# Pair products on one core: three fields loaded twice instead of four, and seven fields loaded by GpSimd in two parts, 14 pairs ahead

**Profile.** How to read it: one execution, slowest core, us unless ns; L and a number is a source line. 1 busy time by engine, 2 the same in 40 slices (tenths; PEclk the granted TensorE clock), 3 DMA queues, 4 the chain that set the end, 5 groups by cost and what they waited for, 6 DMA issues and landing times.

```text
span 815.3 us, 9328 instructions
## 1 busy us (share of the span) xinstructions
PE 767.5 (94%) x3312; PEld 622.6 (76%) x3312; DVE 688.6 (84%) x587; ACT 163.3 (20%) x409; POOL 266.1 (33%) x379
## 2 busy tenths in 40 slices
PE   6999999999999979979989888999999999999993
PEld 4888888888888768768767666778888888888882
DVE  3999999899998868868768787899999998999893
ACT  5322222212221111202212122131221222212200
POOL 6643333323332231313313333242332333323310
PEclk9999999999999999989999999999999999999997
DMA  8999999999999999999999999999999999999997
GB/s 342 428 430 426 427 429 427 429 427 428 427 427 428 430 426 425 428 427 411 410 419 395 415 407 373 371 381 423 409 431 428 417 426 428 410 430 431 426 418 288
DMA packets 43678, 337.47 MB, mean 414 GB/s; under 512 B 4848, under 2 KB 4848, under 8 KB 25200
## 3 DMA queue, kind: packets, MB, share of 16 engines
q1 hardware_dynamic: 31392, 299.64, 87.5%
q10 hardware_dynamic: 12240, 37.23, 11.8%
HBM read 47.45 MB, written 289.41 MB: 413 GB/s over the span
## 4 chain that ended last, share of the span: by engine, by line
PE 61%; DMA 29%; DVE 5%; issue 2%; POOL 1%; SPq 0%; ACT 0%; DVEq 0%; POOLq 0%
DMA out_dram<-pages 28%; PE prod_ps L305 20%; PE prod_ps L307 20%; PE prod_ps L306 20%; DVE pages L409 5%; DMA pages<-x_dram 1%; POOL x_lo L269 1%; DVE x_lo L376 1%; DVE pages L414 0%; SPq L223 0%; SPq L213 0%; POOL w_lo L261 0%; ACT x_hi L345 0%; DVEq L170 0%; POOLq L260 0%
## 5 line engine op out<-in xcount | busy, mean ns | idle before, releaser
L409 DVE TENSOR_TENSOR pages<-prod_ps,pages 128x1024 f32<-128x1024 f32 x550 | 648.2, 1216 | 87.7 <-DMA out_dram<-pages 60.4
L305 PE MATMUL prod_ps<-x_hi,w_hi 128*128 128x512 f32 x1104 | 436.2, 395 | 35.0 <-DVE pages L409 21.0
L306 PE MATMUL prod_ps<-x_lo,w_hi 128*128 128x512 f32 x1104 | 432.8, 392 | 0.0
L307 PE MATMUL prod_ps<-x_hi,w_lo 128*128 128x512 f32 x1104 | 432.3, 392 | 0.0
L261 POOL TENSOR_TENSOR w_lo<-w_sb,w_hi 128x128 fp32r<-128x128 f32 x276 | 131.6, 477 | 490.8 <-ACT w_hi L332 485.4
L305 PEld LDWEIGHTS prod_ps<-x_hi,w_hi 128*128 128x128 f32 x1104 | 208.7, 189 | 93.8 <-issue 26.3
L307 PEld LDWEIGHTS prod_ps<-x_hi,w_lo 128*128 128x128 f32 x1104 | 208.9, 189 | 44.2
L306 PEld LDWEIGHTS prod_ps<-x_lo,w_hi 128*128 128x128 f32 x1104 | 209.1, 189 | 41.5
L332 ACT CAST w_hi<-w_sb 128x128 fp32r<-128x128 f32 x276 | 82.2, 299 | 596.1 <-PE prod_ps L307 587.0
L269 POOL TENSOR_TENSOR x_lo<-pages,x_hi 128x512 fp32r<-128x512 f32 x99 | 136.0, 1375 | 32.6 <-ACT x_hi L345 29.5
L345 ACT CAST x_hi<-pages 128x512 fp32r<-128x512 f32 x132 | 81.8, 622 | 29.1 <-PE prod_ps L307 14.4
## 6 DMA issues: line engine op xcount, KB each, us to landing
out_dram<-pages SPq DMA_DIRECT2D x117, 2048.0 KB, 19.2
out_dram<-pages SPq DMA_DIRECT2D x82, 512.0 KB, 12.6
pages<-x_dram ACTq DMA_DIRECT2D x19, 1024.0 KB, 11.8
w_sb<-w_dram ACTq DMA_DIRECT2D x66, 256.0 KB, 9.8
pages<-x_dram SPq DMA_DIRECT2D x8, 1024.0 KB, 15.2
pages<-x_dram SPq DMA_DIRECT2D x4, 256.0 KB, 4.1
out_dram<-pages SPq DMA_DIRECT2D x4, 256.0 KB, 9.5
w_sb<-w_dram SPq DMA_DIRECT2D x3, 256.0 KB, 5.5
```

What stands on the lines that cost most here:

```text
L305: nc.tensor.matmul(prods[:, cols(b)], hi[:], x_hi[g % X_SLOTS][:], start=True, stop=False)
L306: nc.tensor.matmul(prods[:, cols(b)], hi[:], x_lo[g % X_SLOTS][:], start=False, stop=False)
L307: nc.tensor.matmul(prods[:, cols(b)], lo[:], x_hi[g % X_SLOTS][:], start=False, stop=True).then_inc(prod_ready, 1)
L409: nc.vector.tensor_tensor(page[k][:, half], prod_ps[q % 2][:, half], src[:, half], ALU.mult).then_inc(piece_done, 1)
```

**Timings so far.**

- median of 3 runs: 818.37 us (817.9 to 818.5)
- profiled execution: 817.19 us, span 815.3 us
- TensorE busy: 767.5 us (94%)
- VectorE busy: 688.6 us (84%)
- ScalarE busy: 163.3 us (20%)
- GpSimd busy: 266.1 us (33%)
- DMA: 337.47 MB, mean 414 GB/s over the span
- mean granted TensorE clock: 0.988
- stores of couples / single halves: 117 / 82

**Task.**

```python
r_x = random.normal((2048, 24, 128), float32)          # scaled and shifted slightly
W = random.normal((276, 128, 128), float32) / sqrt(128)

pairs = np.array(list(itertools.combinations(range(F), 2)), dtype=np.int32)
pi, pj = (pairs[:, 0], pairs[:, 1])
xi = x[:, pi, :]
xj = x[:, pj, :]
p = jnp.einsum('bpe,pef->bpf', xi, W) * xj
```

**Change tried.** TWICE goes from 4 to 3, so field 3 joins the fields between. Seven fields (15 down to 9: with TWICE at 3 they are those of the longer rows in the first part) are loaded by GpSimd, each in two transfers of partitions (126 and 2; for field 15 108 and 20). The plan asks for them 14 pairs ahead of their row instead of 7, and GpSimd issues what the plan asks of pair q - 3 at pair q, behind that step's w_lo. The scratch space for GpSimd's transfers goes from 256 to 512. The other fields and the weights stay with ScalarE.

```diff
--- before.py
+++ after.py
@@ -9,7 +9,7 @@
 HALF = 1024
 PAGES = 24
 
-TWICE = 4
+TWICE = 3
 EARLY = 8
 
 LATE = 6
@@ -23,11 +23,20 @@
 
 X_AHEAD_EARLY = 28
 X_AHEAD = 7
+X_AHEAD_POOL = 14
 
 ENOUGH_FREE = 8
 
 RESTED = 6
 SINGLE_AT_END = 6
+
+
+
+POOL_FIELDS = (15, 14, 13, 12, 11, 10, 9)
+POOL_FIRST_PART, POOL_PART = 108, 126
+POOL_ROW = 4096
+
+POOL_BEHIND = 3
 
 COUPLE, LOW, HIGH = range(3)
 
@@ -73,7 +82,7 @@
         loads[0] += [(fields - 2, 1), (fields - 3, 1), (fields - 1, 1)]
         known = set(loads[0])
         for r, (i, _, nth) in enumerate(rows):
-            ahead = X_AHEAD_EARLY if r < EARLY - 1 + TWICE else X_AHEAD
+            ahead = X_AHEAD_EARLY if r < EARLY - 1 + TWICE else X_AHEAD_POOL if i in POOL_FIELDS else X_AHEAD
             if (i, nth) not in known:
                 loads[max(0, self.first[r] - ahead)].append((i, nth))
                 known.add((i, nth))
@@ -152,7 +161,10 @@
 
     def loaded(self, f, nth):
 
-        return 16 * (nth - (f == self.rows[0][0]))
+        return 16 * (nth - (f == self.rows[0][0]) + (f in POOL_FIELDS))
+
+    def by_pool(self, f, nth):
+        return f in POOL_FIELDS and nth == 1
 
 
 def pair_products_kernel(nc, x, w, out):
@@ -269,6 +281,17 @@
                 nc.gpsimd.tensor_tensor(x_lo[g % X_SLOTS][:], page[k][:, cols(b)],
                                         x_hi[g % X_SLOTS][:].bitcast(f32), ALU.subtract).then_inc(x_split, 1)
 
+            def load_x(f, nth):
+                k = plan.field_page[f, nth]
+                for part, kk, count in plan.load_after[f, nth]:
+                    pool.wait_ge(sent(part, kk), 16 * count)
+                if plan.load_freed[f, nth]:
+
+                    pool.wait_ge(piece_done, HALVES * plan.load_freed[f, nth])
+                cut = POOL_FIRST_PART if f == POOL_FIELDS[0] else POOL_PART
+                for rows in (slice(0, cut), slice(cut, P)):
+                    pool.dma_start(page[k][rows], x[f, rows], max_dma_last_dim=POOL_ROW).then_inc(x_loaded[f], 16)
+
             split_x(0, 0)
             for q in range(SPLIT_SLOTS - 1):
                 split_w(q)
@@ -277,6 +300,10 @@
             for q in range(PAIRS):
                 if q + SPLIT_SLOTS - 1 < PAIRS:
                     split_w(q + SPLIT_SLOTS - 1)
+                if q > POOL_BEHIND:
+                    for f, nth in plan.loads[q - POOL_BEHIND]:
+                        if plan.by_pool(f, nth):
+                            load_x(f, nth)
                 r = plan.row_of[q]
                 if r + 1 < ROWS:
                     early = max(plan.first[r], plan.last[r] - 1)
@@ -354,7 +381,8 @@
                     round_w(q + SPLIT_SLOTS - 1)
                 if q:
                     for f, nth in plan.loads[q]:
-                        load_x(f, nth)
+                        if not plan.by_pool(f, nth):
+                            load_x(f, nth)
                 c = q // W_CHUNK + W_SLOTS
                 if q % W_CHUNK == 1 and c < CHUNKS:
                     load_w(c)
@@ -420,7 +448,7 @@
     import concourse.bacc as bacc
     from concourse.bass_utils import run_bass_kernel_spmd
 
-    nc = bacc.Bacc("TRN2", target_bir_lowering=False, num_devices=1, dynamic_dma_scratch_size=256)
+    nc = bacc.Bacc("TRN2", target_bir_lowering=False, num_devices=1, dynamic_dma_scratch_size=512)
     x, w = np.asarray(r_x), np.asarray(L0_rec_W)
     fields = x.shape[1]
     place = {pair: n for n, pair in enumerate((i, j) for i in range(fields) for j in range(i + 1, fields))}
```

**Estimate beforehand.** Transfers were taken to set the pace in the first part, TensorE in the second. Removed load, extra pairs and earlier loading 0 us, pages +2, singles +1, shorter waits -2: +1 us, 819 us, range 809 to 829 us.

**Outcome.** Change in run time: -1.0%.

The changed kernel takes 809.61 us, median of 4 runs (808.79 to 810.65), against 818.13 us for the kernel before beside it. The ratio is 0.9897, interval 0.988 to 0.9915: about 1% faster.

A forecast was written before the change was run, and what follows sets the result against it.

The forecast's parts named there:

- Loading seven fields 14 pairs ahead moves bytes inside a stretch whose total is fixed by the DMA: 0 us.: First part, where transfers set the pace: asking for seven field loads earlier leaves the DMA's total unchanged, 0 us.
- The removed load falls where TensorE sets the pace, 0 us.: Second part: one 1 MB load less saves 2.5 us of DMA, but TensorE sets the pace there, so 0 us.
- One page less for products, and more singles, +3 us.: Fullest point, about eight pairs: 3 of 24 pages left for products instead of 4, +2 us; more pairs stored singly, +1 us.
- the three more pairs ahead of the last part: First part: three more pairs, with only their own 1.1 MB each to move, cost about the same as in the second, 0 us.
- VectorE's 27.5 us of waiting: Near 450 to 500 us, few pages free: VectorE was said to wait 27.5 us for stores to leave their pages.
- ScalarE's 7.2 us and TensorE's 8.1 us of waiting may shrink as GpSimd issues, -2 us.: ScalarE's waiting for a page and TensorE's behind the weight remainder may shrink as GpSimd issues part of the loads, -2 us.
- The rival in the prediction, 812 us: 400 to 550 us: ScalarE free for weights, rested pages; a third of TensorE's lost time returns; faster by over 0.2%: 0.40.

**Why the prediction was wrong.**

I forecast 819 us, no clear gain, where 809.6 us were measured against 818.1 us before: the direction was wrong. The number lies just inside the range of 809 to 829 us, and "faster" had a chance of 0.40, no more than "slower"; that gives no credit to the mechanism, since the gain came by a way that the forecast did not have.

**The main cause.** Seven fields loaded by GpSimd in two uneven parts take work from one DMA engine that lags behind the other fifteen. A store frees its page when the slowest engine has landed. In the kernel before, between 400 and 500 us, the last of a store's sixteen landings comes 8.8 us after the median, and in the changed kernel 1.9 us. Of the 8.5 us gained, about 6.5 are this: 816.1 us with ScalarE loading the same fields whole and equally early, 809.6 us in the changed kernel. Whole loads by GpSimd took 816.3 us, halves of 64 and 64 partitions 816.6 us, and both left the lag at 8.6 us. Which engines are left out decides: with the first load split into 126 and 2 partitions like the other six, instead of 108 and 20, the kernel took 818.5 us and the lag was 8.8 us.

**"Loading seven fields 14 pairs ahead moves bytes inside a stretch whose total is fixed by the DMA: 0 us."** This step failed. It took the sixteen engines for one pool with one rate, and put the two uneven parts at nothing. The bytes stayed the same, but the rate did not: between 400 and 550 us 411 GB/s in the changed kernel and 390 GB/s with whole loads by GpSimd under the same plan. The DMA's busy share, 1.00 with whole loads and 1.02 in the changed kernel, hid that; it is a mean over engines and doesn't show how far one is behind. The part about the 14 pairs was right: with ScalarE loading whole fields, planned 14 pairs ahead, it was 816.1 us, as with 7.

**The removed load falls where TensorE sets the pace, 0 us.** Too small by 1.5 us. With three fields loaded twice instead of four and nothing else changed the kernel took 816.2 us against 817.6. TensorE was not faster for it, ending at 803.0 instead of 802.5 us, but the stretch behind its last matmul fell from 12.8 to 10.7 us, and the last landing there from 5.8 to 3.7 us behind the median. The step looked at the engine that sets the pace and forgot that the end of the kernel is a store.

**One page less for products, and more singles, +3 us.** Too large. That same run has the tighter pages, and 98 half stores instead of 82; it had made 2198 matmuls by 550 us, the kernel before 2200, and its TensorE ended 0.5 us later. So the three more pairs ahead of the last part, the tighter pages and the singles together cost about 0.5 us, where the forecast was 3 us for pages and singles and 0 us for the pairs. (VectorE's 27.5 us of waiting, which the forecast put near 450 to 500 us, are those of 400 to 550 us; no term of the sum rests on them.)

**ScalarE's 7.2 us and TensorE's 8.1 us of waiting may shrink as GpSimd issues, -2 us.** ScalarE's wait for a page did vanish from the list of 400 to 550 us, but it is gone just so where ScalarE issues all loads and three fields are loaded twice. TensorE's wait behind the weight remainder went from 8.1 to 6.9 us. Whole loads by GpSimd took 816.3 us against 816.1 with ScalarE's: 0 us. The rival in the prediction, 812 us because ScalarE and its queue are free for weights and late loads find rested pages, has the right sign with the wrong reason. It was right that time came back in 400 to 550 us, but that was little: TensorE made 577 matmuls there instead of 568, where 663 would be the pace of the second part, so a tenth of what is lost came back and not a third. Of the 28 matmuls that the changed kernel is ahead at 550 us, 19 were gained before 400 us.

**How engines are chosen.** The packet counts of the runs fit 14 engines for 126 partitions, 12 for 108, 10 for 20 and, by ScalarE's queue, 15 for 120. By the Trainium skill, page DMA: Bandwidth & Descriptors, section Why a DMA increments its semaphore by 16 and not by 1, the number of engines is the largest up to 16 that divides the slowest dimension of both sides, some copies by GpSimd excepted. By the same section a queue of SyncE or ScalarE then takes the lowest-numbered, and GpSimd's takes consecutive ones from a cursor that goes round. The traces agree as far as they show it: one engine ran 6.8 us ahead with ScalarE's loads split into 120 and 8 partitions, two with 126 and 2 by either queue, and another split of the first load alone, which takes 22 engines instead of 16, made the difference between 809.6 and 818.5 us.

Three things stay open. No run shows why that engine is late or which number it has; by that rule of the Trainium skill it is neither of the two highest-numbered, since leaving out one or both of them by ScalarE left the lag at 8.8 us between 400 and 500 us. The shift of the cursor by 22 is argued from counts of packets; only its effect was measured. And the kernel with 126 and 2 partitions seven times ran on another chip than the other experiments, where the changed kernel was not timed; that a different engine is late on that chip is a rival that no run excludes.

**What to carry to other kernels.**

Where the DMA sets the pace, look at the spread of a store's landings over the DMA engines, not only at GB/s and the busy share: one engine that lags holds back every buffer. Work can be taken from it by a transfer that leaves it out, if the engines that a queue leaves out include it; with the wrong ones left out, the same trick makes the kernel slower (818.5 to 819.7 us here against 816.1). Such a gain hangs on the transfers ahead: with another split of the first load alone it was gone (818.5 us instead of 809.6), as it would be if the queue deals its engines out in turn.

**What the runs showed of the hardware that was not expected.**

- One of sixteen DMA engines falls behind while the DMA is always busy: 3.5 us at 150 to 200 us, 8.8 us at 400 to 500 us, in the kernel before, which has no transfer by GpSimd. At 550 to 600 us it is 2.5 us behind again.
- A lead is not kept: the engines that ScalarE's 126/2 spared led by 7.9 us at 300 to 350 us and by 0.4 us at 400 to 500 us.
- By the counts, GpSimd's queue sends an engine that it leaves out one 4-byte packet for each data packet of a used one: 96 packets of 4 bytes for 126/2 and 128 for 108/20, where 64/64 has 32.
- A load of 1 MB by GpSimd issued too late costs more than it can give: 7 pairs ahead it was 835.4 us, with 37.1 us of ScalarE's waiting for six of them, 14 ahead 809.6 us.
